# Attention with group norm over 16 images: another order of VectorE's work between the last score tile and the second output stage

**Profiler page.** The page is one execution under the profiler, slowest core; times in us unless marked ns, Lnnn a source line. Parts: engine busy times, 40 slices in busy tenths (PEclk is TensorE's granted clock), DMA queues, the critical chain, the costliest instruction groups (busy, mean ns, idle before and its releaser), DMA issues.

```text
span 2267.0 us, 28143 instructions
## 1 busy us (share of the span) xinstructions
PE 2190.5 (97%) x9425; PEld 1783.5 (79%) x9425; DVE 1410.4 (62%) x2280; ACT 670.9 (30%) x1113; POOL 839.1 (37%) x487
## 2 busy tenths in 40 slices
PE   7999999999999999999999999999999999999998
PEld 5878878787787878878788787887878788787886
DVE  6784766837567475675847657375673757747454
ACT  3231423313233141322414223142331323314131
POOL 3343343333434234333433434234332343323433
PEclk9999999999999999999999999999999999999999
DMA  7003021120302103021030211203021030210101
GB/s 162 19 24 89 1 72 39 45 67 0 96 15 56 56 9 93 9 60 51 22 89 0 69 42 36 75 0 89 22 56 56 5 97 9 60 51 15 60 1 56
DMA packets 109259, 106.03 MB, mean 47 GB/s; under 512 B 8492, under 2 KB 74032, under 8 KB 109232
## 3 DMA queue, kind: packets, MB, share of 16 engines
q1 hardware_dynamic: 109184, 105.68, 16.5%
q10 hardware_dynamic: 48, 0.01, 0.0%
HBM read 72.10 MB, written 33.55 MB: 47 GB/s over the span
## 4 chain that ended last, share of the span: by engine, by line
PE 61%; issue 17%; DVE 11%; POOL 7%; ACT 2%; DMA 1%; SPq 1%; POOLq 0%; DVEq 0%; ACTq 0%
PE psum L790 12%; PE psum L792 12%; PE psum L791 12%; PE psum L867 8%; PE psum L868 8%; PE psum L869 8%; DVE score L632 4%; POOL total_part L352 2%; POOL total_part L344 1%; DVE x_t L578 1%; POOL shift L334 1%; ACT v_hi L439 1%; DVE top_part L616 1%; DVE shift L624 1%; DVE total_part L645 1%
## 5 line engine op out<-in xcount | busy, mean ns | idle before, releaser
L867 PE MATMUL psum<-v_hi,pt_hi 128*128 128x512 f32 x1024 | 413.7, 404 | 58.4 <-DVE x_res L657 55.1
L868 PE MATMUL psum<-v_lo,pt_hi 128*128 128x512 f32 x1024 | 409.3, 400 | 0.0
L869 PE MATMUL psum<-v_hi,pt_lo 128*128 128x512 f32 x1024 | 409.1, 400 | 0.0
L790 PE MATMUL psum<-t_hi,xn_hi 128*128 128x512 f32 x1024 | 406.4, 397 | 0.2 <-DVE v_lo L524 0.2
L792 PE MATMUL psum<-t_hi,xn_lo 128*128 128x512 f32 x1024 | 405.0, 396 | 0.0
L791 PE MATMUL psum<-t_lo,xn_hi 128*128 128x512 f32 x1024 | 405.0, 395 | 0.0
L322 POOL TENSOR_TENSOR x_res<-x_res,out_bias 128x512 f32<-128x512 f32 (+1 forms) x144 | 179.4, 1256 | 513.3 <-DVE top_part L616 284.4
L344 POOL TENSOR_TENSOR total_part<-total_part,score 128x512 f32<-128x512 f32 x192 | 308.5, 1607 | 44.9 <-ACT score L456 30.1
L451 ACT ACTIVATE score<-psum 128x512 f32<-128x512 f32 x256 | 151.3, 599 | 481.7 <-PE psum L792 480.4
L616 DVE TENSOR_TENSOR top_part<-top_part,score 128x512 f32<-128x512 f32 x192 | 167.4, 872 | 192.7 <-ACT score L451 190.4
L867 PEld LDWEIGHTS psum<-v_hi,pt_hi 128*128 128x128 f32 x1024 | 199.3, 195 | 111.1 <-DVE x_res L657 64.0
(11 more groups left out here) (101 smaller groups left out, 2988.0 us busy)
## 6 DMA issues: line engine op xcount, KB each, us to landing
x_res<-in_x_dram SPq DMA_DIRECT2D x128, 256.0 KB, 2.8
out_dram<-x_res SPq DMA_DIRECT2D x128, 256.0 KB, 2.1
x_blk<-in_x_dram SPq DMA_DIRECT2D x240, 128.0 KB, 3.0
score<-in_x_dram SPq DMA_DIRECT2D x16, 128.0 KB, 7.7
w_q<-in_L_conv_wq_dram SPq DMA_DIRECT2D x4, 256.0 KB, 4.6
w_k<-in_L_conv_wk_dram SPq DMA_DIRECT2D x4, 256.0 KB, 7.5
w_v<-in_L_conv_wv_dram SPq DMA_DIRECT2D x4, 256.0 KB, 8.1
w_p<-in_L_conv_wp_dram SPq DMA_DIRECT2D x1, 1024.0 KB, 11.2
```

Of the source, the lines that this page charges most:

```text
L790: nc.tensor.matmul(dst, s_hi_, m_hi_, start=n == 0, stop=False)
L867: nc.tensor.matmul(dst, pt_hi[:, m, queries], v_hi[:, m, :], start=m == 0, stop=False)
L868: nc.tensor.matmul(dst, pt_hi[:, m, queries], v_lo[:, m, :], start=False, stop=False)
L869: last = nc.tensor.matmul(dst, pt_lo[:, m, queries], v_hi[:, m, :], start=False, stop=m == NT - 1)
```

**Starting point.**

| what | before |
|---|---|
| time, median of 3 runs | 2271.57 us (2271.07 to 2275.23) |
| span of the profiled execution | 2267.0 us |
| TensorE matmul (PE) busy | 2190.5 us, 97%, 9425 matmuls |
| VectorE (DVE) busy | 1410.4 us, 62% |
| GpSimd (POOL) busy | 839.1 us, 37% |
| ScalarE (ACT) busy | 670.9 us, 30% |

**Reference program.**

```python
def _L0_conv_ref(x, gamma, beta, wq, bq, wk, bk, wv, bv, wp, bp, index):
    B, H, W, C = x.shape                    # 16, 32, 32, 512
    N = H * W                               # 1024 tokens of an image
    residual = x
    xn = group_norm(x, gamma, beta)         # 32 groups of channels, eps 0.001
    xf = xn.reshape(B, N, C)
    q = xf @ wq + bq
    k = xf @ wk + bk
    v = xf @ wv + bv
    scores = jnp.einsum('bnc,bmc->bnm', q, k) * C ** (-0.5)
    attn = jax.nn.softmax(scores, axis=-1)
    out = jnp.einsum('bnm,bmc->bnc', attn, v)
    out = out @ wp + bp
    return out.reshape(B, H, W, C) + residual
```

**Patch.** Only VectorE's program order inside `image` changes; every instruction stays, and `xn_lo_parts` gets bounds so that it can be split. `norm(b + 1)` goes from behind score step 5 to behind score step 7. `tile_out(b, 0)` goes from behind `tile_shift(b, 1)` to between the low parts 1 and 2 of the next image. `tile_out(b, 1)` goes from behind all eight `shifts` and the first `row_part` to behind the second shift. The four `row_part` of the next image go from ahead of `tile_out(b, 2)` to behind the last `pt_lo_parts`, ahead of `totals(b, 1)`. The two output banks and the other engines' programs are as they were.

```diff
--- before.py
+++ after.py
@@ -589,8 +589,8 @@
                     nc.vector.scalar_tensor_tensor(out=row[:], in0=x_t[:, k, :], scalar=wq_bk[:, k:k + 1],
                                                    in1=row[:], op0=ALU.mult, op1=ALU.add).then_inc(s_rv, 1)
 
-            def xn_lo_parts(n):
-                for k in range(KC):
+            def xn_lo_parts(n, first=0, end=KC):
+                for k in range(first, end):
                     dve.wait_ge(s_xh, n * KC + k + 1)
                     lo_part(xn_lo[:, k, :], x_t[:, k, :], xn_hi[:, k, :], s_xl)
 
@@ -746,25 +746,27 @@
                     if more:
                         if m == 3:
                             variance(b + 1)
-                        if m == 5:
-                            norm(b + 1)
+                if more:
+                    norm(b + 1)
                 totals(b, 0)
                 if more:
-                    xn_lo_parts(b + 1)
+                    xn_lo_parts(b + 1, 0, 2)
+                tile_out(b, 0)
+                if more:
+                    xn_lo_parts(b + 1, 2, KC)
                 tile_shift(b, 1)
-                tile_out(b, 0)
-                shifts(b, 1, 0, NT)
-                if more:
-                    for k in range(KC):
-                        row_part(b + 1, k)
-                        if k == 0:
-                            tile_out(b, 1)
-                for i in range(1 if not more else 2, TH):
+                shifts(b, 1, 0, 2)
+                tile_out(b, 1)
+                shifts(b, 1, 2, NT)
+                for i in range(2, TH):
                     tile_out(b, i)
                 for j in range(KC):
                     pt_lo_parts(b, 1, 2 * j, 2 * j + 2)
                     if more:
                         split_lo_part(b + 1, "t", 0, j)
+                if more:
+                    for k in range(KC):
+                        row_part(b + 1, k)
                 totals(b, 1)
                 for i in range(TH, NT):
                     tile_out(b, i)
```

**After the run.** Run time went down by 2.9%.

The changed kernel took 2207.85 us (median of 4 runs, 2205.82 to 2209.65) where the kernel before took 2273.4 us (4 runs, 2271.07 to 2276.66). The ratio is 0.9711, 95% interval 0.9698 to 0.9724: about 65 us, 2.9%, faster. The prediction was 2212 us, 2185 to 2242.

A forecast was written before the change was run, and what follows sets the result against it. The prediction took TensorE to bound the kernel, kept waiting by VectorE's late read-out. Removed waits and slow clock, then new waits and their slow clock: 2271.6 - 91 + 24 + 8 = about 2212 us, range 2185 to 2242.

The forecast's parts named there:

- waits for the first read-out go: Ahead of each image's third output tile: TensorE's wait for the first tile's read-out disappears, 3.55 us an image.
- slow clock behind them goes: Matmuls after the third output tile's wait: running near 1.2 GHz ends, saving 2.5 us an image.
- new wait in the second output stage: Sixth tile's read-out, waiting for its residual from GpSimd: TensorE waits 1.6 us an image, 24 us in all.
- slow clock behind new waits: Second output stage: matmuls slow down after a few of the waits for the sixth tile's read-out, 8 us in all.
- The first wait: First output stage: read-outs end near 1252 and 1257.7 us, before output tiles end near 1253.4 and 1258.9.
- The clock term: After the third output tile's wait: 13 matmuls took 5.49 us instead of 3.0, so 2.5 us an image is regained.
- GpSimd's lead: GpSimd's chain to the second output stage: starts about 2 us earlier, while TensorE runs 6 us ahead.
- The norm: Next image's norm, moved behind the last maximum: that maximum ends, and GpSimd's chain starts, about 2 us earlier.
- The row term: Next image's row parts, now behind the low parts: should end before the sums arrive; no cost in the sum.
- The way to a slower kernel: Second output stage: delayed sums raise waits to about 4.5 us plus 2.5 slow clock, giving 2286 us; slower by over 0.2%: 0.06.

**Why the prediction was right, and where its terms were off.**

The main cause of the 65 us: in each of 15 images TensorE used to wait 2.7 to 4.6 us ahead of the third output tile for the first tile's read-out, which VectorE had placed behind a shift that waits for GpSimd. The change puts that read-out, and the second one, ahead of when their banks are wanted. The first output stage of an image fell from 28.1 to 21.8 us in the image that was read, and over the span the waits for read-outs fell from 55.1 to 20.7 us and TensorE's busy time by 27.6 us. With only the first read-out put back, the kernel took 2261.26 us, ratio 0.9966 to the kernel before, against 0.9711 for the whole change.

But this gain is kept only with all of the moves. The first read-out moved alone gave 2274.45 us, ratio 1.002: the wait went to the second read-out. Both read-outs moved, with norm and row term as before, gave 2258.78 us, ratio 0.9956: in the image that was read the first stage was free of waits, and the second took 26.7 us instead of the 21.8 of the kernel before. Norm and row term decide how much of the gain comes back there.

Point by point:

| step of the prediction | predicted | measured |
|---|---|---|
| waits for the first read-out go, 15 images | -53 us | -51 us (the 15 waits ahead of the third tile) |
| slow clock behind them goes | -38 us | -27.6 us (TensorE busy time) |
| new wait in the second output stage | +24 us, 1.6 each | +17 us, 0.92 to 1.41 each |
| slow clock behind new waits | +8 us | none in the 15 images |
| sum | -59 us | -62 us (spans), -65 us (medians) |

- **The first wait.** The first two read-outs were to end 9.6 and 15.3 us after the start of the first output stage, each ahead of its bank's next use at 11.0 and 16.5. They ended at 9.7 and 15.5 us, and none of the 15 images waits there any more.
- **The clock term was too large.** It was worked out from one image with 13 matmuls at 0.43 us in place of 0.23, and put on all 15. In the trace of before, 13 of the 15 waits had slow matmuls behind them, 7 to 14 each. With 27.6 us the term was 10 us smaller than the 37.5 predicted. Two other terms were too large on the other side (new waits 17 us instead of 24, their clock 0 instead of 8), and so the sum fell close: it is better than its parts.
- **The new wait was named rightly, and GpSimd's lead was right for a wrong reason.** The wait was to stand on GpSimd's addition of the bias to the sixth tile, since TensorE moves up by 6 us and GpSimd by 2. Without that addition the kernel took 2184.66 us, ratio 0.9623, and the second output stage 21.8 us instead of 23.3. The sixth tile's read-out did move up, from 52.3 to 49.5 us after the start of the first output stage (means of images 2 to 15). The prediction put its 2 us down to the earlier maximum alone. With the row term alone put back the read-out began at 52.1 us, with the norm alone put back at 50.2, with both put back at 52.6. So the norm's move gave 0.5 to 0.7 us of the lead and the row term's 2.4 to 2.6, which the prediction did not count, and the term of the new wait came out near by luck.
- **The norm.** Behind the last maximum it lets GpSimd's reduction start about 2 us earlier, said the prediction. It started 1.9 us later with the norm alone put back. That cost 13 us by the medians and 16 by the ratios (2220.58 us, ratio 0.9783), but the sixth tile's read-out was only 0.7 us later: most of the head start was not left at the end of the chain.
- **The row term was priced at nothing, and this is the step that missed.** The prediction asked only whether it ends before the sums arrive. It does not: the last row part started beside GpSimd's reduction of the sums, took 3.08 us instead of 1.29, and ended at 1250.83 us with the reduction, which ended at 1250.75. That cost the sums little: the reduction took 3.52 us there and 3.25 in the kernel before. What the prediction left out is that in the old place the row parts run beside GpSimd's adds of the exponentials and slow them. With the row term alone put back, the seven adds took 14.4 us instead of 11.2, the second output stage 26.0 instead of 23.3, and the kernel 2245.75 us, ratio 0.9901: 38 us of the gain by the medians, 43 by the ratios, hang on this move. The sixth tile's read-out came 2.55 us later in the mean image, and 15 images make 38.
- **The way to a slower kernel did not come.** It was that the late row term delays the sums until TensorE waits about 4.5 us in the second output stage. The read-out of the fifth tile, the first that needs the sums, cost TensorE no wait in the 15 images, and the one wait of that stage was 0.92 to 1.41 us.

The row parts read both of their tiles from SBUF, and so do GpSimd's adds. The Trainium skill says in "SBUF — State Buffer", section "Who interferes with whom", that a VectorE instruction with two SBUF inputs contends with a GpSimd instruction that reads SBUF. The traces agree with that: the adds averaged 1635 ns over the span with the row term put back and 1441 ns after the change, and the row parts took 2125 and 1285 ns in the median. The same page of the Trainium skill, section "Summary: rules for kernel authors", also has the second one to issue fully blocked until the first finishes. The traces do not bear that out in full, though the ends of GpSimd's records are rough. The last row part of the image started at 1247.75 us, beside a reduction that ran from 1247.23 to 1250.75, and ended at 1250.83; had it been blocked to the end of the reduction, its 1.29 us would have ended near 1252.04. Row parts beside adds took 2.12 us and the adds 2.16, each about 1.29 alone, and not one the time of both.

The granted clock was 0.88 in the first output stage before and 1.00 in that stage after; behind the waits the matmuls stood 0.43 us apart. The Trainium skill, "TensorE: Matmul & The Clock Gate", Part 1, gives two levels, 1.2 GHz and 2.4 GHz, and 426.7 ns from one 512-column matmul to the next at the lower one. The trace agrees with that; at the upper level these float32r matmuls stood 0.227 us apart, where that page of the Trainium skill has 215.7 ns.

**What to carry to other kernels.**

Read every deadline of the in-order engine, not only the wait that shows: here the first read-out, moved by itself, handed its wait to the second one, and both together handed it to the next stage. Before moving work, look at which engine runs beside it in the new and in the old place; TensorE did not wait for the row term, and its old place still cost about 38 us by slowing GpSimd's adds. A cost taken from one image's slow clock should be counted over all images before it is multiplied.

**What the runs showed of the hardware.**

- Whether a wait is followed by slow matmuls is not settled by its length alone. With the first read-out put back, all 15 waits were 3.06 to 3.08 us, and 13 had 6 to 14 slow matmuls behind them; before the change a wait of 3.64 us had none and one of 2.67 us had seven. With both read-outs moved, norm and row term as before, five of the six waits of 2.1 to 2.8 us had them, and after the change none of the 15 waits of 0.92 to 1.41 us did.
- GpSimd was idle for 5.6 to 6.6 us ahead of each of its 81 reductions over the partitions in the trace of after, and for 6.7 to 7.9 us behind the 62 of them where that trace names nothing that the next instruction waited for. In the image that was read it was 6.16 us ahead of and 7.20 us behind the one of the sums, which itself took 3.5 us. The bias addition that followed was what TensorE still waited for. No run took a part of these 7 us away; what they consist of stays open.
- A row part with two SBUF inputs (128x1024 in fp32) took 1285 ns alone, 2125 ns beside GpSimd's adds (in the median, with the row term put back) and 3080 ns where it met GpSimd's reduction of the sums. In the images that were read an add of 128x512 took 1.29 us with no two-input instruction of VectorE beside it, 1.62 us beside the low parts of the probabilities and 2.16 us beside a row part.
